# Cross-attention scores computed keys by queries, one fp32 product for each key tile

## What was changed

The host also passes x and the context transposed, padded to 13 full key tiles. The scores come out with 128 keys on the partitions and 256 queries in the columns: for each key tile one fp32 product of the transposed context as loaded with a query matrix that holds the norms' weights. The key's mean and scale are left out of that product; the scale (`rstd`) is applied per partition in the maximum and in the exponential. The maximum over the key tiles is taken elementwise, transposed and reduced, split in three fp32r rows, and subtracted by a further product with 3 rows on the partitions, whose other side, minus the standard deviations, is spread to these rows by 12 small DMAs. The sum of the exponentials is a 129th column of the values. ScalarE makes the values, and no probabilities are transposed. The score banks are seven, each with two halves of 256 columns; 13 halves hold scores, and the 14th (`half_ps`) serves every small transpose and the last product. The special orders for the first and the last batches, with the products that only kept TensorE busy there, are gone. The removed score product and the new code around it (all else that is removed stands in the listing above, and new small steps of constants and queries are cut):

```diff
-                    nc.tensor.matmul(bank, q_hi[p][:, qs], k_hi[p][:, ks], start=True, stop=False)
-                    nc.tensor.matmul(bank, q_hi[p][:, qs], k_lo[p][:, ks], start=False, stop=False)
-                    last = nc.tensor.matmul(bank, q_lo[p][:, qs], k_hi[p][:, ks], start=False, stop=True)
...
-GROUP = 4
-NW, BANK = 4, 512
+BANK = 512
+BANKS = 7
+RAW_CUT = 7
+GROUPS = 4
+SLOTS = -(-KT // GROUPS)
+SHIFT_ROWS = 3
...
+        def scores_at(i):
+            half = i // BANKS
+            return s_ps[i % BANKS][:, half * SQ:(half + 1) * SQ]
...
+            def load_keys(c):
+                if not c.first(2):
+                    sp.wait_ge(scores_done, c.shift(-2).upto(KT, KT))
+                sp.dma_start(ct[c.parity][:, :], ctx_t[c.n]).then_inc(ct_in[c.parity], 16)
...
+            def spread_std(c):
+                p = c.parity
+                sp.wait_ge(std_evac, c.upto(1, 1))
+                if not c.first(2):
+                    sp.wait_ge(shifted, c.shift(-2).upto(KT, KT))
+                for r in range(SHIFT_ROWS):
+                    for s in range(SLOTS):
+                        lo = (r * SLOTS + s) * GROUPS
+                        sp.dma_start(std_rows[p][r:P:32, s * P:(s + 1) * P].bitcast(f32),
+                                     std_t[lo:lo + GROUPS, :]).then_inc(std_rows_in[p], 16)
...
             def iteration(b):
+                new, old = b.shift(2), b.shift(-2)
                 if b.known and b.n == 0:
                     load_late_constants()
+                do(load_queries, new)
+                do(load_keys, new)
+                do(spread_std, b)
+                do(load_raw, new, True)
+                do(load_raw, new, False)
+                do(load_residual, b)
+                do(store, old)
...
+            def scores(c, i):
                 p = c.parity
+                if i == 0:
+                    pe.wait_ge(q_done, c.upto(1, 1))
+                    pe.wait_ge(ct_in[p], c.loads(16))
+                if i < BANKS and not c.first(1):
+                    pe.wait_ge(exp_done, c.shift(-1).upto(KT, i + BANKS + 1 if i + BANKS < KT else i + 1))
+                if i >= BANKS:
+                    pe.wait_ge(top_steps, c.upto(KT, i - BANKS + 1))
+                if i == BANKS - 1 and c.shift(-2).exists() and not c.first(2):
+                    pe.wait_ge(y_evac, c.shift(-2).upto(1, 1))
+                at, keys = scores_at(i), slice(i * P, (i + 1) * P)
+                nc.tensor.matmul(at, ct[p][:, keys], q[p][:, :], start=i < BANKS, stop=True,
+                                 skip_group_check=True).then_inc(scores_done, 1)
...
+            def shift_scores(c, i):
+                if i == 0:
+                    pe.wait_ge(top_rows_evac, c.upto(1, 1))
+                    pe.wait_ge(std_rows_in[c.parity], c.loads(16 * SLOTS * SHIFT_ROWS))
+                if i >= BANKS:
+                    pe.wait_ge(exp_done, c.upto(KT, i - BANKS + 1))
+                at, group, slot = scores_at(i), row_group(i), i // GROUPS
+                nc.tensor.matmul(at, std_rows[c.parity][group, slot * P:(slot + 1) * P], top_rows[group, :],
+                                 start=False, stop=True, skip_group_check=True).then_inc(shifted, 1)
...
+            def pv(c, t, i):
+                if i == 0 and t == 0 and not c.first(1):
+                    pe.wait_ge(u_done, c.shift(-1).upto(QT, QT))
+                if i == 0:
+                    if t == 0 and c.first(1):
+                        pe.wait_ge(zq_done, c.shift(1).upto(1, 1))
+                    if t == 1:
+                        pe.wait_ge(u_done, c.upto(QT, 1))
+                        if c.shift(2).exists():
+                            pe.wait_ge(zq_done, c.shift(2).upto(1, 1))
+                        if c.shift(-1).exists() and not c.first(1):
+                            pe.wait_ge(gate_done, c.shift(-1).upto(1, 1))
                 if t == 0:
+                    pe.wait_ge(v_done, c.upto(KT, i + 1))
+                    pe.wait_ge(exp_done, c.upto(KT, i + 1))
+                r = rows(i)
+                last = nc.tensor.matmul(u_ps, probs[c.parity][0:r, i, t * P:(t + 1) * P], values[c.parity][0:r, i, :],
+                                        start=i == 0, stop=i == KT - 1, skip_group_check=True)
+                if i == KT - 1:
+                    last.then_inc(pv_done, 1)
...
             def iteration(b):
                 nxt, prev, old = b.shift(1), b.shift(-1), b.shift(-2)
+                for i in range(0, 2):
+                    do(scores, b, i)
+                do(transpose_std, b)
+                do(scores, b, 2)
+                do(transpose_y, old)
+                for i in range(3, 8):
+                    do(scores, b, i)
+                do(queries, nxt)
+                for i in range(8, 11):
+                    do(scores, b, i)
                 do(receptance_and_key, old)
+                for i in range(11, KT):
+                    do(scores, b, i)
+                for i in range(0, 4):
+                    do(pv, prev, 1, i)
+                do(transpose_tops, b)
+                for i in range(4, 9):
+                    do(pv, prev, 1, i)
+                do(transpose_top_cols, b)
+                for i in range(9, KT):
+                    do(pv, prev, 1, i)
+                for i in range(0, BANKS):
+                    do(shift_scores, b, i)
+                for lo in (0, 3):
+                    for i in range(lo, lo + 3):
+                        do(pv, b, 0, i)
+                    for i in range(lo, lo + 3):
+                        do(shift_scores, b, i + BANKS)
+                for i in range(6, 8):
+                    do(pv, b, 0, i)
+                do(transpose_queries, nxt)
+                for i in range(8, 12):
+                    do(pv, b, 0, i)
                 do(value, old)
+                do(pv, b, 0, 12)
...
+            def exponentials(c, i):
+                p, r = c.parity, rows(i)
+                act.wait_ge(shifted, c.upto(KT, i + 1))
+                if i == 0 and not c.first(2):
+                    act.wait_ge(pv_done, c.shift(-2).upto(QT, QT))
+                nc.scalar.activation(probs[p][0:r, i, :], scores_at(i)[0:r, :], ACT.Exp,
+                                     scale=rstd[p][0:r, i:i + 1]).then_inc(exp_done, 1)
...
             def iteration(b):
                 nxt, prev, old = b.shift(1), b.shift(-1), b.shift(-2)
                 if b.known and b.n == 1:
                     gates()
+                do(normalise_x1, old)
+                do(make_values, b, 0)
+                do(copy_std, b)
+                for i in range(1, 4):
+                    do(make_values, b, i)
                 do(copy_y, old)
+                for i in range(4, 9):
+                    do(make_values, b, i)
+                do(queries, nxt)
+                for i in range(9, KT):
+                    do(make_values, b, i)
+                do(gate_and_relu, old)
+                do(zero_half, b)
+                do(copy_top_rows, b)
                 do(exponentials, b, 0)
                 do(attention_out, prev, 1)
+                for i in range(1, 9):
+                    do(exponentials, b, i)
+                do(copy_queries, nxt)
+                for i in range(9, KT):
+                    do(exponentials, b, i)
                 do(attention_out, b, 0)
...
+            def maximum(c, i):
+                p, r = c.parity, rows(i)
+                dve.wait_ge(scores_done, c.upto(KT, i + 1))
+                if i < 2:
+                    if i == 0 and not c.first(1):
+                        dve.wait_ge(tops_transposed, c.upto(1, 0))
+                    nc.vector.tensor_scalar(tops[i][:, :], scores_at(i), rstd[p][:, i:i + 1], None,
+                                            ALU.mult).then_inc(top_steps, 1)
+                    return
+                so_far = tops[i % 2]
+                dve.wait_ge(top_steps, c.upto(KT, i - 1))
+                nc.vector.scalar_tensor_tensor(so_far[0:r, :], scores_at(i)[0:r, :], rstd[p][0:r, i:i + 1],
+                                               so_far[0:r, :], ALU.mult, ALU.max).then_inc(top_steps, 1)
...
+            def split_maximum(c):
+                dve.wait_ge(tops_transposed, c.upto(1, 1))
+                nc.vector.tensor_reduce(top[:, :], half_ps.rearrange("p (t k) -> p t k", t=QT), op=ALU.max,
+                                        axis=AXIS.X).then_inc(top_done, 1)
+                dve.wait_ge(top_done, c.upto(1, 1))
+                if not c.first(1):
+                    dve.wait_ge(top_rows_done, c.upto(1, 0))
+                for t in range(QT):
+                    bias = q_b2[c.parity][:, t:t + 1]
+                    last = nc.vector.tensor_scalar(top_cols[:, t, :, 0:2].bitcast(f32r),
+                                                   top[:, t:t + 1].unsqueeze(2).broadcast_to([P, GROUPS, 2]), bias, bias,
+                                                   ALU.add, ALU.subtract)
```

(173 more changed lines are left out.)

838 lines of the change are left out of this document (298 added, 540 removed).

## What the kernel has to compute

```python
# _layernorm(x, w, b) = (x - mean) * rsqrt(var + 1e-5) * w + b
q = _layernorm(query, ln1_w, ln1_b)          # query = _layernorm(x)
k = _layernorm(key, ln2_w, ln2_b)            # key = value = ctx
v = _layernorm(value, ln3_w, ln3_b)
scaled = jnp.einsum('bqd,bkd->bqk', q, k) / inv_scale_factor
probs = jax.nn.softmax(scaled, axis=2)
out = _layernorm(jnp.einsum('bqk,bkd->bqd', probs, v), ln4_w, ln4_b)
x = x + jnp.tanh(g_xattn[0]) * out
# then with y = _layernorm(x): r, k from y mixed with the token before it
x = x + jnp.tanh(g_ffn[0]) * sigmoid(xr @ W_r.T) * (relu(xk @ W_k.T) ** 2 @ W_v.T)
```

## Baseline

| | before |
|---|---|
| measured time, median of 3 (lowest, highest) | 299.47 us (298.89, 299.80) |
| the profiled execution's span | 297.2 us |
| TensorE busy | 278.1 us (94%) |
| VectorE busy | 258.9 us (87%) |
| GpSimd busy | 224.6 us (76%) |
| ScalarE busy | 188.7 us (64%) |
| granted TensorE clock | 1.00, in the last 17 us 0.97 |
| moved by DMA | 20.08 MB, mean 68 GB/s |

### Profiler output for the unedited kernel

The page is one execution under the profiler, slowest core; times in us unless marked ns, Lnnn a source line. Parts: engine busy times, 40 slices in busy tenths (PEclk is TensorE's granted clock), DMA queues, the critical chain, the costliest instruction groups (busy, mean ns, idle before and its releaser), DMA issues.

```text
span 297.2 us, 7934 instructions
## 1 busy us (share of the span) xinstructions
PE 278.1 (94%) x2159; PEld 270.5 (91%) x2159; DVE 258.9 (87%) x828; ACT 188.7 (64%) x373; POOL 224.6 (76%) x464
## 2 busy tenths in 40 slices
PE   0678999999999999999999999999999999999995
PEld 0577999999999999999999999999999999999884
DVE  2887799999999999999999999999999998786852
ACT  1125767686676768686766767676866767676621
POOL 1558887978979797988889797989889797942330
PEclk9999999999999999999999999999999999999999
DMA  5650504031232314041332314040322300010000
GB/s 161 155 150 0 149 18 132 3 107 58 74 93 71 93 18 146 0 119 45 73 91 71 93 57 107 0 136 28 88 75 71 93 18 20 2 35 2 18 19 19
DMA packets 21471, 20.08 MB, mean 68 GB/s; under 512 B 2960, under 2 KB 17232, under 8 KB 21456
## 3 DMA queue, kind: packets, MB, share of 16 engines
q1 hardware_dynamic: 16384, 17.80, 21.6%
q10 hardware_dynamic: 5072, 2.10, 2.5%
HBM read 17.80 MB, written 2.10 MB: 67 GB/s over the span
## 4 chain that ended last, share of the span: by engine, by line
PE 49%; POOL 25%; issue 12%; DVE 10%; POOLq 1%; ACT 1%; SPq 0%; DVEq 0%
PE u_ps L497 16%; POOL norm L375 12%; PE t_ps L485 8%; POOL rstd L349 6%; PE s_ps L472 5%; PE s_ps L470 5%; PE s_ps L471 5%; PE s_ps L512 4%; DVE neg_s L868 2%; PE m_ps L537 2%; POOL rstd L357 2%; PE m_ps L541 1%; DVE k_lo L855 1%; POOL xb L388 1%; DVE x L924 1%
## 5 line engine op out<-in xcount | busy, mean ns | idle before, releaser
L375 POOL TENSOR_SCALAR norm<-raw,neg_mean,rstd 128x128 f32<-128x128 f32 (+1 forms) x200 | 105.7, 544 | 4.7 <-POOL rstd L349 4.1
L497 PE MATMUL u_ps<-norm,pt 128*128 128x128 f32 (+1 forms) x832 | 108.4, 276 | 0.0
L497 PEld LDWEIGHTS u_ps<-norm,pt 128*128 128x128 f32 (+1 forms) x832 | 100.3, 192 | 0.1
L653 ACT ACTIVATE pt<-t_ps 128x512 f32<-128x512 f32 (+1 forms) x128 | 64.2, 519 | 45.7 <-PE t_ps L485 44.7
L868 DVE TENSOR_SCALAR_CACHE_REDUCE neg_s<-s_ps 128x1604 f32<-128x1604 f32 x32 | 60.6, 1893 | 16.0 <-PE s_ps L472 15.9
L485 PE MATMUL t_ps<-ident,probs 128*128 128x128 f32 (+1 forms) x416 | 63.6, 273 | 0.5 <-ACT pt L653 0.5
L662 ACT ACTIVATE probs<-neg_s,neg_max 128x1601 f32<-128x1601 f32 x32 | 52.2, 1630 | 5.4 <-DVE neg_s L868 4.6
L789 DVE BATCH_NORM_STATS2 stats<-raw 128x6 f32<-128x128 f32 (+1 forms) x208 | 48.9, 277 | 5.3 <-DMA raw<-in_ctx 5.2
L485 PEld LDWEIGHTS t_ps<-ident,probs 128*128 128x128 f32 (+1 forms) x416 | 49.3, 141 | 2.1 <-ACT pt L653 1.0
L470 PE MATMUL s_ps<-k_hi,q_hi 128*128 128x402 f32 x128 | 47.1, 368 | 1.4 <-DVE neg_s L868 1.0
L472 PE MATMUL s_ps<-k_hi,q_lo 128*128 128x402 f32 x128 | 44.2, 345 | 0.0
(11 more groups left out here) (84 smaller groups left out, 353.4 us busy)
## 6 DMA issues: line engine op xcount, KB each, us to landing
raw<-in_ctx SPq DMA_DIRECT2D x15, 512.0 KB, 3.6
raw<-in_ctx SPq DMA_DIRECT2D x18, 256.0 KB, 3.5
xq<-in_x SPq DMA_DIRECT2D x16, 128.0 KB, 3.0
xres<-in_x SPq DMA_DIRECT2D x16, 128.0 KB, 2.7
out_x<-result ACTq DMA_DIRECT2D x16, 128.0 KB, 3.1
raw<-in_ctx SPq DMA_DIRECT2D x16, 32.5 KB
raw<-in_ctx SPq DMA_DIRECT2D x16, 1.5 KB
w_raw<-in_L_ffn_W_r SPq DMA_DIRECT2D x1, 64.0 KB, 3.7
```

The costliest lines, as they stand in the source:

```text
L375: last = nc.gpsimd.tensor_scalar(norm[p][0:r, t, :], raw[p][0:r, t, :], neg_mean[p][0:r, t:t + 1], rstd[p][0:r, t:t + 1], ALU.add, ALU.mult)
L497: last = nc.tensor.matmul(u_ps[:, 0:D], pt[g][0:r, j * P:(j + 1) * P], norm[c.parity][0:r, tile, :], start=(tile == 0), stop=(tile == KT - 1))
L653: nc.scalar.activation(pt[g][0:r, 0:n], bank[0:r, 0:n], ACT.Copy).then_inc(p_evac, 1)
```

## Expected

The prediction took a softmax ring of about 19 us a batch, not TensorE's 15.7 us, to bound the kernel. Sixteen times 19 is 304, plus 33 for the ends, gave 336 us, range 311 to 358.

## Timing with the edit

New time over old: 1.980, so slower.

The changed kernel takes 592.39 us (588.67 to 595.81) against 299.20 us for the kernel before on the same chip: 1.980 times as long, with an interval of 1.971 to 1.988. The profiled execution spans 586.3 us. The forecast of slower held; the time of 336 us and its range did not.

The account below looks back on a forecast made before the run.

Parts of the forecast that it names:

- forecast of slower: Whole kernel: the change makes it slower, chance 0.85, against 0.13 for faster and 0.02 for within 0.3%.
- the time of 336 us and its range: Whole kernel after the change: 336 us predicted, range 311 to 358 us.
- TensorE's own work: TensorE, each batch: 8.7 us of transposes and score products go, 8.2 us are added, leaving 15.7 us.
- a ring of 19 us: Softmax, each batch: VectorE's tail, maxima, join to shift, and exponentials close in about 19 us, not overlapping the next batch's ring.
- VectorE's tail: VectorE after the first query tile's products: the sum's inverse, six statistics and the output steps before maxima, 2.8 us.
- maxima and mixing: VectorE, each batch: 13 maxima with the token mixing, 6.8 us.
- join to the first exponential: Between maxima and exponentials: join, transpose, reduce, split, transpose, copy and shift, 3.2 us.
- exponentials and two evictions: ScalarE, each batch: 13 exponentials with two evictions, 6.4 us.
- The spread of the deviations: Issue order: the spread is issued behind the next keys' 832 KB load; named with no time of its own.
- the sum of the prediction: Whole kernel: sixteen batches of 19 us are 304, plus 33 for the ends, 336 us.
- the ends: Outside the sixteen batches, at the kernel's two ends: 33 us in the forecast's sum.

## Looking back

### Why the prediction was wrong, point by point

**The main cause.** Of the 293 us that the change added, 179 come from an in-order issue queue, SyncE's, together with the order of work behind it on VectorE; no busy share shows it. In each batch of 35.05 us VectorE, and behind it TensorE, stood still for 10 us, waiting for a context load that SyncE could not issue: it stood behind the keys' load, which waits for the batch's last score, and behind twelve small transfers of 6.6 us of issuing, and VectorE's order had two statistics of that data ahead of the split of the maximum. Putting the deviations and the raw loads ahead of the keys' load, and the split ahead of the statistics, brought 592.4 us down to 413.3 us, with the same instructions (179 us). Changing SyncE's order alone gave 514.8 us (deviations first) or 496.0 us (raw loads first), VectorE's alone 504.4 us: three times the next wait took over, for the same queue. The other 114 us are taken up below.

**TensorE's own work falls a little, to 15.7 us a batch, and nothing waits for it.** Right as far as it went: the score product of 256 columns keeps the cadence of 0.22 us a record at full clock, and TensorE is no longer the limit; the sum of 15.7 us itself wasn't measured. The prediction started from 16.2 us a batch before the change, which counted from batch to batch are 16.50. That the clock would stay at 1.00 was taken over from the trace before without a word, and was wrong: during the exponentials of each batch it was at 0.50, and a row of eight records took 1.72 us instead of 0.89. With TensorE's idle 10 us filled by 46 products the clock stayed up in most batches, and a batch took 31.8 us instead of 35.05.

**The softmax becomes a ring of 19 us that nothing overlaps.** The mechanism is there, but it isn't what set the time. Its parts, read at full clock from the kernel with both orders changed, are VectorE's tail 2.9 us (2.8 forecast), maxima and mixing 7.3 (6.8), join to the first exponential 3.9 (3.2), exponentials and two evictions 6.4 (6.4), and 2.0 that the prediction left out: from the last exponential over the last values product to VectorE's turn for the sum's inverse, which it takes late since its order puts steps before it that wait for GpSimd. That would be 22.4 us, but some of it is slack: 1.06 us of idle VectorE work put into it lengthened a batch at full clock only by 0.29 us, so the ring itself closes there in at most 21.3 us. At half clock, where a batch takes 23.2 to 24.0 us and with that work 23.6 to 25.1, the ring may well be what sets it. In the changed kernel the last two batches, which have nothing more to load, took 19.4 and 18.1 us.

**"The spread of the deviations is also issued behind the next keys' 832 KB load."** This is the step that failed: a place in SyncE's queue that the prediction saw, named, and put into its sum at nothing. It ended as a wait of 9.9 us in each batch (79.0 us over 8 batches). Three things were missing: the twelve issues themselves (0.55 us each), the raw load behind them in the same queue, and the reader of that load ahead of the split on VectorE. Taken together, two changes of order were worth 12.8 us a batch (35.05 to 22.30), of which some 3 us are the clock, if it is worth there what the 46 products showed. Over the whole kernel that was 179 us, seven tenths of the 256 us between 336 us and 592 us.

**What is left, 413 against 299 us.** A batch is 22.1 us at full clock and was 16.5, and it is again SyncE's queue, now in a circle with the store of the result, that sets it at full clock. The rest stands at the start: the first batch's token difference comes at 75.2 us with both orders changed, at 54.2 us before. In the changed kernel it comes at 99.4 us. Against the sum of the prediction, the 77 us over 336 are 53 for batches of 22.3 us instead of 19, and 24 for the ends, which take 56 us (413.3 less sixteen times 22.3) where the sum had 33 and named no source for it. That the circle would open by issuing the twelve transfers elsewhere is argued, not shown.

The Trainium skill names this kind of limit in "Perfetto Trace Analysis", section "Optimizing DMA Performance": a kernel can be bound by the sequencer that issues the transfers, whose track is then solid with them. Here the trace agrees in part: twelve transfers of 2 KB stand in a solid row of 6.6 us, but over a batch of 35 us SyncE issues for only some 9.4 us, and the queue was the limit all the same.

### What to carry to other kernels

Before an operation is moved to another data layout, write down each in-order queue, that of the issuing engine too, as a list with its waits, and ask of every load: what stands ahead of it, and who reads it, and what stands behind that reader. A wait for late work (here the last score) at the head of a queue, and a burst of small transfers behind it, delay every load behind both. When one order is mended and the time falls by less than the wait that went, look for the second wait that the same queue feeds before the theory is dropped.

### What the runs showed of the hardware

A small transfer held SyncE as long as a large one, or longer: the twelve transfers of 2 KB were issued in 6.61 us, 0.55 us each, the 832 KB of the keys took 0.34 us to issue, and both raw loads together 0.88 us.

A wait of TensorE filled with transposes and the same wait filled with products ended at different clocks. In the changed kernel TensorE was idle from 317.1 us, and the granted clock was down to 0.78 on average in the slice from 320 to 322 us and at 0.50 (the 1.2 GHz level) in the next:

```profile
318.00:320.00 2.00, 0.00 (x0) 0.00 (x0) 0.00 (x0) 0.00 (x0) 0.00 (x0) 1.00 0.19 70
320.00:322.00 2.00, 0.00 (x0) 0.00 (x0) 0.00 (x0) 0.00 (x0) 0.00 (x0) 0.78 0.02 4
322.00:324.00 2.00, 0.00 (x0) 0.00 (x0) 0.00 (x0) 0.00 (x0) 0.00 (x0) 0.50 0.50 101
```

With eighty transposes put into that wait (8.90 us, 304.18 to 313.1 us in that kernel) it was at 1.00 (2.4 GHz) up to 316 us, and it was at 0.50 from 318 us on, for the exponentials; 46 fp32 products in the same place, 10.44 us, kept it at 1.00 in most batches. The transposes left 1.1 us of the wait open and the products nothing, so the pair alone doesn't settle that the kind of instruction is the reason. The Trainium skill, in "TensorE: Matmul & The Clock Gate", section "Part 4: PE-mode transpose", says that a transpose doesn't count as a busy TensorE in the same way. The two runs fit that in how they end, but the trace also shows the clock at 1.00 through all of the transposes, so here they did not act like an idle TensorE either.

A ScalarE step of 128 columns with a scale and a bias per partition (`values`, 0.48 us mean) was recorded as long as an exponential of 256 columns (0.48 us mean).
